# Two GNN layers on one core: blocks normalized in pairs, more node groups stored, and four groups gathered before pass 1 ends

**Profiler page.** The page is one execution under the profiler, slowest core; times in us unless marked ns, Lnnn a source line. Parts: engine busy times, 40 slices in busy tenths (PEclk is TensorE's granted clock), DMA queues, the critical chain, the costliest instruction groups (busy, mean ns, idle before and its releaser), DMA issues.

```text
span 2520.5 us, 31556 instructions
## 1 busy us (share of the span) xinstructions
PE 1697.5 (67%) x11180; PEld 1469.1 (58%) x11181; DVE 1148.9 (46%) x3201; ACT 555.2 (22%) x985; POOL 1180.2 (47%) x1257
## 2 busy tenths in 40 slices
PE   2067766777666777666776982677767776777677
PEld 2056655666555666555655762666656665666566
DVE  4045555555555555555555870232422332233234
ACT  0023322333323332323333430111111111111111
POOL 7645555455555455554555007244444444444430
PEclk7578888888888888888888985778877877787788
DMA  4223222223222223222222222223232323232321
GB/s 127 57 60 88 78 77 77 86 77 90 77 78 78 85 77 90 78 78 80 83 82 85 80 96 74 77 84 103 67 100 70 105 64 97 74 105 64 101 69 48
DMA packets 80039, 205.95 MB, mean 82 GB/s; under 512 B 39325, under 2 KB 40893, under 8 KB 76703
## 3 DMA queue, kind: packets, MB, share of 16 engines
q1 hardware_dynamic: 28688, 127.68, 13.5%
q0 software_dynamic: 39808, 61.22, 11.3%
q10 hardware_dynamic: 11376, 14.90, 2.0%
HBM read 139.91 MB, written 63.80 MB: 81 GB/s over the span
## 4 chain that ended last, share of the span: by engine, by line
PE 44%; another core or an unknown queue 25%; issue 16%; ACT 9%; DVE 4%; DVEq 1%; ACTq 1%; POOL 0%; DMA 0%; POOLq 0%
PE ps_hid L546 9%; PE ps_bt L642 7%; PE ps_hid L645 5%; PE ps_xt L645 5%; ACT edges L784 4%; PE ps_win L730 3%; ACT shared L824 3%; PE ps_hid L625 3%; PE ps_xt L625 3%; PE ps_hid L543 3%; PE ps_xt L520 2%; PE ps_hid L571 2%; ACTq L288 1%; PE ps_bn L611 1%
## 5 line engine op out<-in xcount | busy, mean ns | idle before, releaser
L430 POOL DMA_INDIRECT rows<-in_x_nat,idx x782 | 741.2, 948 | 650.0 <-PE ps_xt L520 348.0
L430 POOL DMA_INDIRECT rows<-x1s_table,idx x462 | 436.9, 946 | 611.1 <-DVE acc L1281 367.9
L546 PE MATMUL ps_hid<-w,edges 128*128 128x192 f32 x1568 | 392.9, 382 | 0.0
L543 PE MATMUL ps_hid<-b_split,ones_b 128*128 128x384 bf16 x392 | 149.3, 381 | 350.9 <-ACT shared L824 224.0
L546 PEld LDWEIGHTS ps_hid<-w,edges 128*128 128x128 f32 x1568 | 332.7, 230 | 20.3 <-issue 9.7
L1281 DVE TENSOR_TENSOR acc<-acc,ps_win 96x80 f32 x98 | 22.9, 234 | 557.5 <-PE ps_win L721 540.9
L543 PEld LDWEIGHTS ps_hid<-b_split,ones_b 128*128 128x128 bf16 x392 | 42.4, 108 | 390.6 <-ACT shared L824 250.4
L784 ACT ACTIVATE edges<-ps_hid 128x768 f32<-128x768 f32 x196 | 159.0, 811 | 460.4 <-remote 223.4
L1099 DVE TENSOR_SCALAR ps_fix<-squash 128x8 f32<-128x8 f32 x98 | 16.6, 170 | 483.0 <-ACT squash L803 479.1
L1137 DVE TENSOR_TENSOR shared<-cell,ps_fix 128x1200 f32<-128x1200 f32 (+1 forms) x128 | 218.5, 1707 | 0.0
L493 PE MATMUL ps_win<-hot,edges 128*98 128x80 f32 x1568 | 165.9, 263 | 56.0 <-issue 45.7
(11 more groups left out here) (157 smaller groups left out, 2627.6 us busy)
## 6 DMA issues: line engine op xcount, KB each, us to landing
b_table<-shared SPq DMA_DIRECT2D x96, 600.0 KB, 3.2
edges<-b_table SPq DMA_DIRECT2D x12, 2400.0 KB
wide<-b_table SPq DMA_DIRECT2D x12, 2400.0 KB
rows<-in_x_nat,idx POOLq DMA_INDIRECT x782
edges<-in_edge_t ACTq DMA_DIRECT2D x96, 128.0 KB
rows<-x1s_table,idx POOLq DMA_INDIRECT x462
wide<-in_x_t SPq DMA_DIRECT2D x1, 2376.5 KB
out_nodes<-y SPq DMA_DIRECT2D x49, 48.0 KB
```

Of the source, the lines that this page charges most:

```text
L430: nc.gpsimd.indirect_dma_start(out=rows[slot][:, k, :], out_offset=None, in_=table, in_offset=bass.IndirectOffsetOnAxis(ap=idx[:, TG * g + ...
L543: nc.tensor.matmul(ps_hid[j][:, 0:2 * HC], ones_b[:, :], flat(b1_split[:, :, :]), start=True, stop=False)
L546: mm = nc.tensor.matmul(ps_hid[j][:, HC * q:HC * (q + 1)], feat[u][:, P * m:P * (m + 1)], w1[:, :], start=False, stop=(q == 1))
```

**Starting point.**

- median of 3 runs: 2511.72 us (2510.31 to 2516.68)
- the profiled execution's own time: 2522.35 us
- its span: 2520.5 us
- mean granted TensorE clock: 0.816
- TensorE busy (matmul / weight load): 1697.5 us (67%) / 1469.1 us (58%)
- VectorE / ScalarE / GpSimd busy: 1148.9 us (46%) / 555.2 us (22%) / 1180.2 us (47%)
- HBM traffic over the span: 81 GB/s

**Computes.**

```python
edge_input = concatenate([x[src], edge_attr], -1)                    # 100000 x 128
messages = gelu(edge_input @ mW1 + mb1) @ mW2 + mb2
gates = sigmoid(gelu(edge_input @ gW1 + gb1) @ gW2 + gb2)
aggregated = segment_sum(messages * gates, dst, 6250)
update = gelu(concatenate([x, aggregated], -1) @ uW1 + ub1) @ uW2 + ub2
h = x + update
x = layernorm(x + (layernorm(h) * ln_g + ln_b))
# second layer: graph convolution, with weighted degrees
deg = segment_sum(edge_weight, dst) + 1
dinv = rsqrt(deg)
h = x @ W
out = segment_sum(h[src] * dinv[src] * edge_weight * dinv[dst], dst) + h * dinv**2 + b
return layernorm(x + out)
```

**Modification.**

- Pass 1 normalizes node blocks in pairs. Of every four groups, one even step does the sums and statistics of two blocks (and the second statistics of the two before), and the next even step the roots and the results (the function is cut in two).
- Dense groups lie at 6 of every 14 groups instead of 5 of every 12, and one is left out: 41 dense groups. The cells of 30 are stored, those of 11 are built in pass 2. In pass 1 two and three tiles alternate from step to step. In a step with three, the second tile is done between the halves, and the transposition and the copy of the next rows come after the second half instead of the first.
- Four gathered groups (1, 4, 6, 7) are gathered while pass 1 still runs, from a second table that holds the first 41 blocks; edges with a source in a later block read a row of zeros there. The 8 late blocks are added for them by a small dense part with cells of its own, in the turns of the first two built groups.
- 53 more gathered groups are dealt to the turns by a table, and no turn comes behind the last dense group. Stored cells are loaded in two halves, each as its half of the buffer is free.
- The last 8 blocks are transposed in two lots of 4.

The diff, cut to its core:

```diff
-ROW = 12
-STARTS = (0, 3, 5, 8, 10)
-KINDS = "PBPBP"
-FIRST_BUILT = KINDS.index("B")
-NONE_YET = (0, 1)
-ONE_MORE = (12, 22, 32)
+ROW = 14
+STARTS = (0, 3, 5, 8, 10, 12)
+MAKE = 11
 MIXED = NG // ROW * ROW
-DENSE = [g for g in range(MIXED) if g % ROW in STARTS]
-KIND = [KINDS[d % len(KINDS)] for d in range(len(DENSE))]
+SITES = [g for g in range(MIXED) if g % ROW in STARTS]
+LEFT_OUT = (18,)
+SITE = [i for i in range(len(SITES)) if i not in LEFT_OUT]
+DENSE = [SITES[i] for i in SITE]
+KIND = ["B" if (MAKE * d - MAKE) % len(SITE) < MAKE else "P" for d in range(len(SITE))]
 NTURN = len(DENSE)
 BUILT = [d for d in range(NTURN) if KIND[d] == "B"]
 STORED = [d for d in range(NTURN) if KIND[d] == "P"]
-GATHERED = [g for g in range(NG) if g not in DENSE]
-DT = NTURN * TG
-PAIRS = len(STORED) * TG // 2
-PAIR_AT = 2
+FIRST_BUILT = BUILT[0]
+EARLY = (1, 4, 6, 7)
+NE = len(EARLY)
+DONE_B = 41
+LATE_B = NB - DONE_B
+LATE_C = LATE_B * WD
+GATHERED = list(EARLY) + [g for g in range(NG) if g not in DENSE and g not in EARLY]
+DT0 = len(SITES) * TG
+DT = DT0 + NE * TG
+CELL_AT = 2
+BATCHES = NG - CELL_AT
+MADE = (2, 3)
+FIRST = [sum(MADE[m % 2] for m in range(n)) for n in range(BATCHES + 1)]
+READY = 3
 CELLS = 2 * HW
+EARLY_IN = {BUILT[0]: (0, 1), BUILT[1]: (2, 3)}
+TAKES = (0, 0, 2, 2, 1, 2, 2, 1, 2, 2, 0, 1, 2, 2, 1, 2, 0, 0, 2, 1, 2, 1, 2, 2, 2, 1, 2, 2, 1, 2, 0, 2, 0, 1, 2, 1, 1, 2, 2, 2, 2)
...
 
-            def load(d):
+            sp.wait_ge(s_zero, 1)
+            sp.dma_start(x1s_early[DONE_B * P:(DONE_B + 1) * P, :], y[:, 0, :]).then_inc(s_zeroed, 16)
+            def load(d, h):
                 if d < NTURN and KIND[d] == "P":
-                    p = STORED.index(d)
-                    sp.dma_start(unit_b[d % 2], b_table[P * p:P * (p + 1), :]).then_inc(s_loaded[d % 2], 16)
+                    p, half = STORED.index(d), slice(TG * HW * h, TG * HW * (h + 1))
+                    sp.dma_start(unit_b[d % 2][:, half], b_table[P * p:P * (p + 1), half]).then_inc(s_loaded[d % 2][h], 16)
 
             def outputs(q):
                 for first, n, ready, _ in PARTS:
@@ -400,22 +439,31 @@
                             sp.dma_start(out_view[:, first + m, :], y[:, m, :]).then_inc(s_out, 16)
 
             def end1():
-                for n in range(PAIRS):
-                    p, v = n // (TG // 2), n % (TG // 2)
-                    sp.wait_ge(s_pair_out, 2 * n + 2)
-                    sp.dma_start(b_table[P * p:P * (p + 1), 2 * CELLS * v:2 * CELLS * (v + 1)], ready_b[n % 2]).then_inc(s_stored[n % 2], 16)
-                for i in range(2):
-                    sp.wait_ge(s_stored[i], 16 * (PAIRS // 2))
+                for n in range(BATCHES):
+                    for i in range(FIRST[n], FIRST[n + 1]):
+                        p, k = i // TG, i % TG
+                        sp.wait_ge(s_tile_out, i + 1)
+                        sp.dma_start(b_table[P * p:P * (p + 1), :].rearrange("p (h k x) -> p h k x", h=2, k=TG)[:, :, k, :],
+                                     ready_b[i % READY].rearrange("p (h x) -> p h x", h=2)).then_inc(s_stored[i % READY], 16)
+                    b = n // 2 - LAG - 5
+                    if n % 2 == 0 and 0 <= b < DONE_B:
+                        sp.wait_ge(s_xs, b + 1)
+                        sp.dma_start(x1s_early[P * b:P * (b + 1), :], x_nat[:, b, :]).then_inc(s_early, 16)
+                for i in range(READY):
+                    sp.wait_ge(s_stored[i], 16 * (FIRST[BATCHES] // READY))
                 sp.wait_ge(s_win, NG)
-                load(0)
-                for m in range(1, LAST, 2):
-                    sp.wait_ge(s_xs, NB - LAST + m + 1)
-                    sp.dma_start(x1s_view[:, NB - LAST + m, :], x_nat[:, NB - LAST + m, :]).then_inc(s_xsw, 16)
+                load(0, 0)
+                load(0, 1)
+                for b in range(NB - 2 * LAST + 1, NB, 2):
+                    sp.wait_ge(s_xs, b + 1)
+                    sp.dma_start(x1s_view[:, b, :], x_nat[:, b, :]).then_inc(s_xsw, 16)
                 for q in range(NTURN):
+                    sp.wait_ge(s_rowhalf, q + 1)
+                    load(q + 2, 0)
                     sp.wait_ge(s_rowsum, q + 1)
-                    load(q + 2)
-                    outputs(q)
-                outputs(NTURN)
+                    load(q + 2, 1)
+                    outputs(q - 1)
+                outputs(NTURN - 1)
...
             with pool.If(hard < 1):
+                pool.wait_ge(s_zeroed, 16)
+                pool.wait_ge(s_early, 16 * DONE_B)
+                for i in range(NE):
+                    pool.wait_ge(s_xt, NG - SLOTS + i + 1)
+                    early_gathers(i)
+                pool.wait_ge(s_xt, NG)
                 pool.wait_ge(s_xsw, 16 * NB)
                 for i, g in enumerate(GATHERED):
                     if i >= SLOTS:
                         pool.wait_ge(s_acc2, PLACE[GATHERED[i - SLOTS]] + 1)
-                    gathers(g, i % SLOTS, x1s_table, s_rows2)
+                    if i >= NE:
+                        gathers(g, slot_of(i), x1s_table, s_rows2, i % SLOTS)
...
+                building = easy and g >= CELL_AT
+                n = g - CELL_AT if building else None
+                more = building and FIRST[n + 1] - FIRST[n] == 3
                 if building:
-                    pair_cells(g - PAIR_AT, 0, g)
+                    tile_cells(FIRST[n], 0, n, g)
                 for half in range(2):
                     if half == 0:
-                        if building and g > PAIR_AT:
-                            pe.wait_ge(s_pair_out, 2 * (g - PAIR_AT))
+                        if building and n > 0:
+                            pe.wait_ge(s_tile_out, FIRST[n])
                         if isinstance(g, int) and g == 0:
                             pe.wait_ge(s_w1, W1_LANDED)
                             pe.wait_ge(s_bias, 1)
@@ -546,10 +610,13 @@
                             mm = nc.tensor.matmul(ps_hid[j][:, HC * q:HC * (q + 1)], feat[u][:, P * m:P * (m + 1)], w1[:, :],
                                                   start=False, stop=(q == 1))
                     mm.then_inc(s_pre, 1)
-                    late = isinstance(g, int) and g >= NG - 2
+                    if more and half == 0:
+                        pe.wait_ge(s_tile_out, FIRST[n] + 1)
+                        tile_cells(FIRST[n] + 1, 0, n, g)
+                    late = more or isinstance(g, int) and g >= NG - 2
                     if half == late and not (isinstance(g, int) and g == NG - 1):
                         if building:
-                            pe.wait_ge(s_pair_out, 2 * (g - PAIR_AT) + 1)
+                            pe.wait_ge(s_tile_out, FIRST[n + 1] - 1)
                         transposes(k + (v + 1) // SLOTS, (v + 1) % SLOTS)
                     for also in beside[2 * half:2 * half + 2]:
                         if also is not None:
@@ -559,27 +626,21 @@
                 if u == 0 and not (isinstance(g, int) and g == 0):
                     window1(g - 1, 1, easy)
                 if building:
-                    pair_cells(g - PAIR_AT, 1, g)
-            def pair_cells(n, i, g):
-                if i == 0:
-                    pe.wait_ge(s_pair_hot, n + 1)
+                    pe.wait_ge(s_gelu, 2 * g + 2)
+                    tile_cells(FIRST[n + 1] - 1, 1, n, g)
+            def tile_cells(i, pair, n, g):
+                if i == FIRST[n]:
+                    pe.wait_ge(s_tile_hot, n + 1)
                     pe.wait_ge(s_feat, g + 1)
-                else:
-                    pe.wait_ge(s_gelu, 2 * g + 2)
                 for m in range(2):
-                    mm = nc.tensor.matmul(ps_pair[i][:, m, 0:HW], pair_low[n % 2][:, i, :], pair_place[n % 2][:, 2 * i + m, :],
+                    mm = nc.tensor.matmul(ps_pair[pair][:, m, 0:HW], ring_low[:, i % RING, :], ring_place[:, 2 * (i % RING) + m, :],
                                           start=True, stop=True)
-                mm.then_inc(s_pair_cells, 1)
+                mm.then_inc(s_tile_cells, 1)
...
                     cells2(FIRST_BUILT, k)
-                block1b(NB - LAST - 1)
+                turned_blocks(NB - 2 * LAST)
                 dense_sums(0, range(0, NB - LAST))
-                pe.wait_ge(s_xstc, NB - LAST)
-                pe.wait_ge(s_xs, NB)
+                turned_blocks(NB - LAST)
+            def turned_blocks(b):
+                pe.wait_ge(s_xstc, b)
+                pe.wait_ge(s_xs, b + LAST)
                 for m in range(LAST):
-                    nc.tensor.transpose(ps_bt[0:ND, P * m:P * (m + 1)], x_nat[:, NB - LAST + m, :], ident[:, :]).then_inc(s_xst, 1)
...
+            def early_cells(e):
+                wait(pe, s_early_out, e - 1)
+                for k in range(TG):
+                    if k % (TG // 2) == 0:
+                        pe.wait_ge(s_early_hot, 2 * e + 2 * k // TG + 1)
+                    c = LATE_C * (k % (TG // 2))
```

(192 more changed lines are left out.)

185 lines of the change are left out of this document (110 added, 75 removed).

**Outcome.** The edit cost 9.2% of the run time.

The changed kernel takes 2748.75 us (median of 9 runs, 2734.72 to 2753.91) against 2515.56 us before (10 runs): 1.0923 times as long, 95% interval 1.0901 to 1.0945. It is slower by 9%, where faster was forecast.

The account below looks back on a forecast made before the run. TensorE was taken to set the pace in pass 2. Pass 1 (-14), pass 2 (-19) and the stretch between (-30) summed to -63 us; a little less was taken, giving 2455 us, range 2395 to 2525.

Parts of the forecast that it names:

- The long wait in even groups: Pass 1: ScalarE's 9.36 us of idleness, releaser not named by the trace, taken to lengthen with VectorE's 6.0 us block normalization.
- the forecast for pass 1: Pass 1 as a whole: gain from normalizing two blocks at a time against the cost of added tiles, -14 us.
- Pairs of blocks: Pass 1: two blocks split over two even groups cost about 8.4 us per four groups instead of 12, -86 us.
- 48 added tiles and later rows: Pass 1: 1.5 us for each added tile, with the next rows' copy and transposition coming later, +72 us.
- the strongest way to a slower kernel: Pass 1, odd groups: moved transposition and row copy serial with third tile, 4 us each; 2569 us, chance of slower 0.18.
- Between the passes: Stretch of 103 us with 64 gathers back to back: with 32 issued in pass 1, it shrinks by 30 us.
- pass 2: TensorE sets the pace: fewer built groups -53, dense group +18, early part +18, one gathered group less -2; together -19 us.

**Why the prediction was wrong.**

**The main cause.** While GpSimd's indirect gathers run without a pause of some 2 us, TensorE makes hardly any progress behind the first 4 to 6 us (a hold-up, below), and the change takes that pause away or shortens it. It does so by a side effect. Pass 1 takes a group in two halves. In odd groups the transposition of the next rows now comes behind the second half, and the next one, in the even group, still in the first half. Each frees a buffer of rows, for which GpSimd waits before it gathers a group. Before the change the two releases came 11.7 us apart, with the late transposition alone 8.7 us, in the changed kernel 10.4 us, and one group's eight gathers take 10 us. So GpSimd's pause between the two groups, 2.0 us before, is 0.3 us with the late transposition alone and between 0.3 and 1.5 us in nearly all pairs of the changed kernel, where two groups take 34.0 us instead of 29.0. In one such place TensorE released nobody (no engine that waited for it could go on) from 815.3 to 828.2 us. The late transposition alone, put into the kernel before with no work added, made it 9.15% slower (the whole change: 9.23%). A wait that lets GpSimd start a group only when the last group's rows have landed, put into the changed kernel, took it from 9.23% slower to 0.68%, with the transposition as late as ever. So it is the missing or shortened pause that costs, not a longer chain in the step. The kernel before with GpSimd's gathers merely issued in sixteens lost 14.1%.

**The long wait in even groups.** The prediction saw ScalarE idle for 9.36 us in even groups and 1.59 in odd ones, with a releaser that the trace didn't name, and took it to lengthen with VectorE's normalization of a block. This is the step that failed, and the forecast for pass 1 hung on it. The normalization only stood beside it. With the gathers of pass 1 left out, and the normalization kept, these waits vanished and two groups took 18.2 us instead of 29.0 (2031 us in all instead of 2522). The end of such a wait gives it away: in the kernel before they end at 817.7, 834.5 and 847.1 us, and GpSimd's runs of eight end at 815.8, 833.5 and 845.2. Both waits of a pair of groups lie in the even step (4.31 us up to 834.5 and 9.36 up to 817.7), while the odd step falls into GpSimd's pause of 8 us; that fits its wait of 1.59 us without the block.

**Pairs of blocks, -86 us forecast.** Undone in the changed kernel, they gave a ratio of 1.102 (1.0975 to 1.1065) instead of 1.0923 (1.0901 to 1.0945): they are worth about 24 us, with 7 to 41 possible. The pairs work, but VectorE's chain, which they shorten, was not what the long wait waited for.

**48 added tiles and later rows, +72 us forecast.** With the transposition back in the first half, the changed kernel is 3.1% slower than before. Two groups take 30.6 us instead of 29.0, and its last gather of pass 1 starts 54 us later (1446.9 against 1392.7), in spite of the pairs. With the 24 us of the pairs that is some 78 us for the tiles, a rough estimate from two comparisons with different chips, against 72: the tile was sized about rightly. The price of moving the rows was the miss: 226 us when it is moved alone, or 4.8 us for each of the 47 odd groups that it moves, where the forecast had a part of 1.5 us. The prediction named this move as the strongest way to a slower kernel, at 4 us each, and gave slower a chance of 0.18. That its 4 us come near the 4.8 is luck: it meant that transposition, copy and third tile run one behind the other, and the added wait of GpSimd, which shortens no such chain, took the loss away.

**Between the passes, -30 us, and pass 2, -19 us.** From the first gather out of the full table to the end the changed kernel took 981.0 us instead of 1013.8, so 33 saved where 49 were forecast. But the 32 early gathers took their cost with them: in the 40 us in which they run, TensorE is busy for 8, where it was busy for 80 of the 85 us before, and the end of pass 1 took 156.4 us instead of 113.9. The forecast booked the early gathers as free in pass 1. Together these two parts of the kernel lose 10 us. Even with GpSimd's added wait, the end of pass 1 and pass 2 come to 147.8 + 981.3 us against 113.9 + 1013.8, so nothing is left of the saving.

**The clock** adds to a hold-up but does not cause it: it is still full when the hold-up has begun. In the changed kernel it is granted in full until 818 us and is at 0.5 from 820 on, when TensorE's last recorded work ended at 814.6, and is 0.61 on average from 828 to 834, when the work is back: the window's 16 pieces take 2.92 us there and 1.53 at 811.41. These are the two levels, 1.2 and 2.4 GHz. The Trainium skill, "TensorE: Matmul & The Clock Gate", section "What's actually happening", calls the throttled state the default, which activity releases; by that rule a hold-up is paid a second time behind its end, and the 2.92 us against 1.53 agree.

**What stays open.** How gathers hold TensorE up is not shown. They move little (39 GB/s in the hold-up), and TensorE's matmuls need none of the rows in flight. Traffic as such doesn't do it: from 800 to 802 us of the changed kernel, without a gather, 273 GB/s were moved, mostly stores of cells, TensorE was busy for the whole 2 us, and ScalarE was released without a hold-up (at 801.17 us, after 0.91 us of idleness). Nor is it shown why TensorE still runs for the first 4 to 6 us of a run of gathers; that one run of 16 costs more than two of 8 is measured, that this grace of each run is the reason is read from the timelines. Pauses within each group, put into the kernel before, were expected to make it faster (2350 to 2480 us); the median was 2519 us against 2516, with runs from 2465 to 2532 us, so this reading has no support from them.

**What to carry to other kernels.**

When several engines wake at the same moment from waits whose releaser the profile doesn't name, look at what ends just before, on every engine and queue, those off the critical path included; and before a forecast rests on such a wait, price the stretch of the same kernel where it is absent (here the last 106 us of pass 1 in the kernel before, without gathers: TensorE busy for 94). A buffer's release is a signal to an engine that runs ahead: moving the operation that releases it changes the rhythm of transfers, and that can cost more than the operation. Moving gathers to an earlier place moves their cost to that place, unless nothing else runs there.

**What the runs showed of the hardware.**

- 704 indirect gathers of 128 rows of 384 bytes, issued every 1.25 us, cost 490 us of a kernel whose TensorE waited only 4.5 us in all for their rows: 0.70 us for each.
- The number of gathers is not all: runs of 16 instead of 8 add 14%, with the same gathers in the same order. A pause of 2.3 us, until the rows have landed, brought two groups from 34.0 to 29.8 us (29.0 before the change, with pauses of 2.0); with pauses of 1.3 to 1.5 us they took 33.7.
- While it is held up, TensorE's records look normal: matmuls recorded to end at 814.6 us released others at 828.2.
